# Dividing the softmax rows on VectorE instead of ScalarE, in a fused attention and mixture-of-experts kernel

**Profile.** The page is one execution under the profiler, slowest core; times in us unless marked ns, Lnnn a source line. Parts: engine busy times, 40 slices in busy tenths (PEclk is TensorE's granted clock), DMA queues, the critical chain, the costliest instruction groups (busy, mean ns, idle before and its releaser), DMA issues.

```text
span 1132.6 us, 12620 instructions
## 1 busy us (share of the span) xinstructions
PE 1078.7 (95%) x5036; PEld 512.0 (45%) x5036; DVE 659.1 (58%) x893; ACT 413.7 (37%) x522; POOL 460.9 (41%) x352
## 2 busy tenths in 40 slices
PE   7889979799999999999999999999999999999998
PEld 3545545344444444444444444444444444444443
DVE  4677866884837383738373746465545645463552
ACT  3767765533423133322423242324241423131310
POOL 3446763638262436343444344424442353322211
PEclk9999999999999999999999999999999999999999
DMA  7113001102010100210021002000201020000002
GB/s 241 38 38 112 19 1 38 38 1 75 1 43 33 38 1 1 74 38 1 1 75 38 1 1 75 5 34 1 75 1 38 1 75 1 1 1 1 10 30 110
DMA packets 22058, 39.63 MB, mean 35 GB/s; under 512 B 2672, under 2 KB 3312, under 8 KB 22000
## 3 DMA queue, kind: packets, MB, share of 16 engines
q1 hardware_dynamic: 20864, 38.29, 10.0%
q10 hardware_dynamic: 1136, 0.53, 0.2%
HBM read 34.62 MB, written 4.19 MB: 34 GB/s over the span
## 4 chain that ended last, share of the span: by engine, by line
PE 73%; DVE 19%; issue 3%; ACT 2%; POOL 1%; SPq 0%; DMA 0%; DVEq 0%; ACTq 0%; POOLq 0%
PE pair L1510 13%; PE pair L1514 13%; PE pair L1512 13%; PE pair L1581 10%; PE pair L1583 10%; PE pair L1582 10%; DVE ut L1228 7%; DVE ut L1168 5%; PE pair L1363 1%; PE pair L1404 1%; DVE nmax L934 1%; PE pair L1392 1%; PE pair L1376 1%; DVE st L946 1%; PE pair L1372 1%
## 5 line engine op out<-in xcount | busy, mean ns | idle before, releaser
L1510 PE MATMUL pair<-xoh,woh 128*128 128x512 f16 x896 | 340.4, 380 | 20.9 <-DVE ut L1168 19.4
L1514 PE MATMUL pair<-xoh,wol 128*128 128x512 f16 x896 | 340.3, 380 | 0.0
L1512 PE MATMUL pair<-xol,woh 128*128 128x512 f16 x896 | 340.2, 380 | 0.0
L1240 DVE SCALAR_TENSOR_TENSOR acc<-pair,coef,acc 128x512 f32<-128x512 f32 x128 | 96.0, 751 | 204.0 <-PE pair L1583 203.8
L1581 PE MATMUL pair<-wdh,hh 128*128 128x512 f16 x512 | 194.1, 379 | 3.2 <-DVE am_all L886 2.8
L1582 PE MATMUL pair<-wdl,hh 128*128 128x512 f16 x512 | 194.0, 379 | 0.0
L1583 PE MATMUL pair<-wdh,hl 128*128 128x512 f16 x512 | 194.0, 379 | 0.0
L1168 DVE SCALAR_TENSOR_TENSOR ut<-pair,up_coef,ut 128x1024 f32<-128x1024 f32 x80 | 102.3, 1279 | 105.0 <-PE pair L1514 105.0
L1510 PEld LDWEIGHTS pair<-xoh,woh 128*128 128x128 f16 x896 | 87.9, 98 | 132.6 <-DVE ut L1168 23.4
L552 POOL TENSOR_TENSOR hl<-ut,hh 128x1024 f16<-128x1024 f32 x48 | 104.0, 2169 | 107.1 <-ACT hh L801 107.1
L1168 DVE SCALAR_TENSOR_TENSOR gt<-pair,gt 128x1024 f32<-128x1024 f32 x80 | 97.7, 1221 | 69.8 <-PE pair L1514 68.9
(11 more groups left out here) (163 smaller groups left out, 1177.0 us busy)
## 6 DMA issues: line engine op xcount, KB each, us to landing
raw<-in_L_ffn_Wg_dram SPq DMA_DIRECT2D x8, 1024.0 KB, 5.3
raw<-in_L_ffn_Wu_dram SPq DMA_DIRECT2D x8, 1024.0 KB, 5.2
raw<-in_L_ffn_Wd_dram SPq DMA_DIRECT2D x8, 1024.0 KB, 7.4
acc<-in_x_dram SPq DMA_DIRECT2D x8, 512.0 KB, 5.2
out_dram<-acc SPq DMA_DIRECT2D x16, 256.0 KB, 2.0
ut<-in_ctx_dram SPq DMA_DIRECT2D x7, 512.0 KB, 4.0
ut<-in_ctx_dram ACTq DMA_DIRECT2D x1, 512.0 KB, 3.9
wol<-in_L_xattn_ln_gamma_dram SPq DMA_DIRECT2D x1, 256.0 KB, 6.1
```

What stands on the lines that cost most here:

```text
L1240: nc.vector.scalar_tensor_tensor(a, ps_down[d % 2], coef[:, s % 2, d:d + 1], a, ALU.mult, ALU.add) \
L1510: nc.tensor.matmul(ps[:, t], a, xoh[:, q, left, k], start=(k == 0 and not more), stop=False, skip_group_check=True)
L1512: nc.tensor.matmul(ps[:, t], a, xol[:, q, left, k], start=False, stop=False, skip_group_check=True)
L1514: last = nc.tensor.matmul(ps[:, t], b, xoh[:, q, left, k], start=False, stop=(k == 1), skip_group_check=True)
```

**Old kernel.**

- time, median of 3 runs: 1134.56 us (1134.16 to 1136.71)
- time of the profiled execution: 1134.56 us
- span of the profiled execution: 1132.6 us
- TensorE matmul, busy: 1078.7 us, 95% of the span
- VectorE, busy: 659.1 us, 58%
- GpSimd, busy: 460.9 us, 41%
- ScalarE, busy: 413.7 us, 37%
- chain that ended last: PE 73%, DVE 19%, issue 3%, ACT 2%, POOL 1%

**Task.**

```python
theta_x = einsum('ld,bdt->btl', theta_w, input2) + theta_b
phi_x   = einsum('ld,bdt->blt', phi_w, input1) + phi_b[:, None]
scores  = einsum('btl,bls->bts', theta_x, phi_x)      # 512 x 512 per block
p       = softmax(scores, axis=-1)
g_x     = einsum('ld,bdt->btl', g_w, input1) + g_b
t_x     = einsum('bts,bsl->blt', p, g_x)
h       = relu(normalised(t_x) * ln_gamma + ln_beta)  # mean and variance over the block
x       = x + tanh(g) * (einsum('ol,blt->bot', out_w, h) + out_b + input2)
...     # then LayerNorm, router, and for each expert: (silu(x Wg) * (x Wu)) Wd, summed with weights
```

**Change tried.** The four multiplications of a block by `rinv` move from ScalarE to VectorE. On ScalarE they stood at three places of a turn: one tile behind `relu`, two behind `attended`, one behind `tokens_high`. On VectorE all four stand together, right behind the reciprocal and ahead of `hidden_statistics`. Shapes, types and the buffer stay as they were (128 x 512, 32-bit, in place), and VectorE now waits for its own reciprocal.

```diff
@@ scalar engine
-            def divided(b, which):
-                for j in which:
-                    act.wait_ge(rinv_ready, b + 1)
-                    nc.scalar.activation(prob[:, j], prob[:, j], ACT.Copy, scale=rinv[:, j:j + 1]).then_inc(prob_ready, 1)
-
...
                 if i >= 2:
                     relu(i - 2)
-                divided(i, (0,))
                 if i == 1:
                     weight_scaled(0, (0,))
...
                 if i >= 1:
                     attended(i - 1)
-                divided(i, (1, 2))
                 act.wait_ge(gx_mm, i + 1)
...
                 if i >= 3:
                     tokens_high(i - 3)
-                divided(i, (3,))
                 if i == 1:
                     weight_scaled(0, (1,))
@@ vector engine
                 nc.vector.reciprocal(rinv[:], rsum[:]).then_inc(rinv_ready, 1)
+                dve.wait_ge(rinv_ready, i + 1)
+                for j in range(TT):
+                    nc.vector.tensor_scalar(prob[:, j], prob[:, j], rinv[:, j:j + 1], None, ALU.mult) \
+                        .then_inc(prob_ready, 1)
                 if i >= 1:
                     hidden_statistics(i - 1)
```

**Estimate beforehand.** Up to about 163 us VectorE, in order, carries the chain; later TensorE sets the time, without slack. Busy blocks +0.5, +2.3, +1.5, quiet +0.6, partly contended +0.5, less 1.4: about +4 us, giving 1138.0 us, range 1131.0 to 1143.0.

**Effect.** The edit cost 0.91% of the run time.

The changed kernel took 1144.8 us (median of 6 runs, 1140.91 to 1146.91), against 1134.58 us for the kernel before in the same comparison: a ratio of 1.0091, 95% interval 1.0076 to 1.0105, 10.2 us slower. The forecast was 1138.0 us, with a range up to 1143.0 us. The profiled execution took 1144.5 us, with a span of 1142.6 us, 10.0 us more than before. In 17 further executions the changed kernel took 1141.89 to 1147.11 us, median 1146.2 us, so 1144.8 us is, if anything, at the low side. All times are medians over a kernel's executions; one of 3898.8 us, in the last experiment, is left out as slow.

The account below looks back on a forecast made before the run.

Parts of the forecast that it names:

- The sign: Whole kernel: slower, with a chance of 0.55; within 0.2% had 0.27 and faster 0.18.
- the terms of the sum: Busy blocks +0.5, +2.3, +1.5 us, four quiet +0.6, one partly contended +0.5, less 1.4 of waits: about +4 us.
- the term for the four quiet blocks: Attention blocks with GpSimd quiet in VectorE's gap: each gains or loses little, about +0.2 us, together +0.6 us.
- the fifth, seventh and eighth block: GpSimd runs through VectorE's gap there, so the multiplies take 3 to 4.5 us: +0.5, +2.3 and +1.5 us.
- one more as partly contended: One attention block, not named, in which GpSimd partly contends with the multiplies on VectorE: +0.5 us.
- a gap behind the reciprocal: VectorE's wait for ScalarE's copy of the attended values, which the multiplies fill; it shrinks to about 1.7 us.
- The wait list that the forecast used: VectorE's waits for ScalarE's copy of the attended values: 19.4 us over seven blocks, 2.3 to 2.4 us in most.
- The hold-up itself: Four multiplies on VectorE take 1.9 us with GpSimd idle, 3 to 4.5 us where GpSimd runs through the gap.
- The small power operation of GpSimd: It starts with VectorE's gap and may hold the multiplies another 0.7 us.
- at most 0.7 us given back: From the fourth block on, ScalarE hands over tokens some 2 us earlier, removing at most 0.7 us of VectorE waits.
- the forecast's own row: VectorE's wait for ScalarE's copy of the attended values in the last block: 5.39 us.
- removed waits: VectorE waits in the attention stage that earlier ScalarE work takes away: 1.4 us off the sum.

Follow-up runs that it names:

- the last experiment: Against the kernel before: first block's multiplies on ScalarE, those of the other seven blocks on VectorE in the form that also sums its row; 1136.2 us, ratio 1.0019.

**Why the prediction failed.**

(Turn i is the pass of the loop that computes the scores and exponentials of block i, and its length is taken from one reciprocal of the row sums to the next.) The sign was right and the size was not: 10.2 us slower where 3.4 us were forecast (1138.0 us against 1134.6 us; the terms of the sum gave 4 us), and outside the range. The step that failed is the term for the four quiet blocks, +0.6 us together: the first four turns lost 6.2 us. The main cause is the first block, which lost 5.7 us, nearly all of it by where its multiplies stand in VectorE's order.

**The main cause was missed: the first block.** The forecast named the fifth, seventh and eighth block as busy and one more as partly contended, and counted the other four, the first one among them, at +0.6 us together, on the reasoning that VectorE has a gap behind the reciprocal into which the multiplies go. The first block has none. No earlier block's attended values exist there, and what follows the reciprocal on VectorE are the reductions for the largest value of the first expert weight, whose result TensorE needs next. Four multiplies ahead of them (3.71 us) made TensorE wait 3.79 us, and the first turn grew from 12.17 to 17.91 us. With the four multiplies of this block alone put back on ScalarE, the kernel took 1138.8 us instead of 1144.8 us; with them alone moved to VectorE, 1139.96 us against 1134.63 us. With all multiplies on VectorE, but the reductions ahead of them in the first turn, it took 1140.32 us. So the first block costs 5.3 to 6.0 of the 10 us, and its place in VectorE's order 4.5 us of them. The block was not quiet either: GpSimd runs two additions from 22.65 us on, and the multiplies took 3.71 us beside them instead of 1.67 us. The trace of the kernel before shows both: GpSimd's additions stand there from 22.75 us on for 2.51 us, and the reductions start 0.2 us behind the reciprocal, at 22.81 us, and TensorE takes up their result at 25.20 us, as soon as they end. The wait list that the forecast used began at 30 us, behind this turn, and gave a total over the seven other blocks.

**TensorE's clock was not in the sum.** In these traces a wait costs more than its length where the granted clock falls in it or behind it. In the first turn, after 3.79 us without work, the clock stood at 0.50 (1.2 GHz) for 6 us, and the first two score products took 3.09 us instead of 1.95 us. With four matmuls that nobody reads put into the wait the clock stayed at 1.00 and the turn was 2.5 us shorter, though VectorE was just as late. The Trainium skill, "TensorE: Matmul & The Clock Gate", section "HAM oscillation — how this bites in real kernels", describes the same: a wait in which TensorE drops to the lower clock and starts its next burst slow. The trace of the first turn agrees with it.

The clock falls in the kernel before too, in turn 3 after a wait of 3.09 us (0.58 and 0.57 from 82 to 86 us), so the falls that count are the added ones. In turn 2 there was none before and one after. TensorE waited 2.58 us for the mean of the hidden layer, against 1.46 us before:

```profile
60.23 0.38 PE L1474 MATMUL pair<-mvh,mean_w 128*128 128x1 f32 x2 [2.58 <-DVE mvh L974]
60.48 2.94 PE L1495 MATMUL pair<-wol,projT 128*128 128x512 f32 x4
```

The two groups behind it took 1.70 us more on the chain than at full clock (2.81 + 2.43 us against 1.82 + 1.72 us), on top of 1.1 us that VectorE was late. That is the whole +2.82 us of this turn. A smaller delay was enough for a fall: with the multiplies in the form that also sums its row, VectorE was 0.4 us late in this turn, TensorE waited 1.86 us, the clock fell and the turn still took 2.1 us more than before.

**The third block, counted as quiet, was not.** The forecast read where GpSimd's instructions stood before. It does not name its partly contended block; it is taken here as the sixth, which leaves the turns 1, 2 and 3 as quiet beside the first. In turn 2 GpSimd's subtraction waits for a cast of ScalarE, which stood behind one of the divisions. Before:

```profile
51.66 1.03 ACT L615 CAST woh<-raw 128x1024 f16<-128x1024 f32 x1
...
52.76 2.27 POOL L419 TENSOR_TENSOR wol<-raw,woh 128x512 f16<-128x512 f32 x2 [1.06 <-ACT woh L615]
```

And after, with the reciprocal at 55.68 us:

```profile
55.45 1.04 ACT L615 CAST woh<-raw 128x1024 f16<-128x1024 f32 x1
...
55.88 3.48 DVE L1072 TENSOR_SCALAR gt<-gt,rinv 128x512 f32<-128x512 f32 x4
...
56.57 2.51 POOL L419 TENSOR_TENSOR wol<-raw,woh 128x512 f16<-128x512 f32 x2
```

GpSimd used to start 1.94 us behind the reciprocal (52.76 - 50.82), clear of where the multiplies now stand, and now starts 0.89 us behind it. The freed ScalarE brought it forward into the multiplies: 3.48 us instead of 1.67 us for four. Turn 5 has the same pattern, +2.08 us where 0.5 us were forecast; there the clock stayed up, the statistics came 1.13 us later against the reciprocal, and VectorE's subtraction of two one-column means behind them was held by GpSimd and took 1.04 us instead of 0.16 us.

**The hold-up itself was read rightly.** It was forecast that four multiplies take 1.9 us alone and 3 to 4.5 us where GpSimd runs. They took 1.67 us in turns 1 and 3 and 3.48 to 3.71 us in the other six. The Trainium skill, "SBUF — State Buffer", section "Who interferes with whom", says that this operation in its two-port mode and a GpSimd instruction exclude each other for a whole instruction, and that the form which also writes out its accumulator doesn't enter that mode. The traces agree: in the summing form the multiplies took 0.74 to 0.75 us each in every turn, whatever GpSimd did, and the kernel 1139.16 us instead of 1144.8 us.

**Smaller steps.** The small power operation of GpSimd was given 0.7 us of hold-up in quiet blocks. It cost nothing: in turns 1 and 3 it ran at the same time as the multiplies, which still took 1.67 us, and it was itself stretched from 0.70 to 0.95 us. So these turns gained 0.8 and 1.6 us where the forecast had +0.2 us and at most 0.7 us given back; in turn 3 TensorE's longest wait also shrank, from 3.09 to 2.20 us. Turn 4 was forecast at +0.5 us and measured +0.53 us, turn 6 at +2.3 and measured +1.70 us. In turn 6 that is partly luck: the statistics came 1.2 us later against the reciprocal, and TensorE's clock also fell (0.56 and 0.59 from 143 to 147 us), which the forecast did not have. Turn 7 was forecast at +1.5 us, though the forecast's own row gave it a gap of 5.39 us and its own price for the multiplies was at most 4.5 us. It gave back 1.18 us: the multiplies took 3.69 us, and VectorE still waited 0.62 us for ScalarE behind them. The last four turns together lost 3.1 us where the terms gave 4.8 us less up to 1.4 us of removed waits, so this part of the sum came out by misses that cancel.

With the first block on ScalarE and the other seven in the summing form the kernel took 1136.2 us, 1.3 us over the kernel before. The order of the first turn and the hold-ups by GpSimd, each with the clock that TensorE loses behind it, are nearly all of the loss. With the first block on ScalarE in both kernels, the summing form took off 2.6 of the 4.2 us of the later blocks (1138.8 to 1136.2 us; their intervals against the kernel before overlap). How the 4.2 us divide between hold-up and clock was not isolated; the clock's part in turn 2 is 1.7 us by the trace.

**What to carry to other kernels.**

Before work goes into an engine's gap, look at every turn of the loop, the first and the last above all: a wait that a total shows for seven turns may not exist in the other one, and something that another engine needs may stand in its place. An engine that is relieved starts its followers earlier, so ask what these will now run beside. Where TensorE has to wait, count the wait and what the lower clock may make of the work behind it: here a delay of 0.4 us in one turn went with a loss of 2.1 us.

**What the runs showed of the hardware.**

- A multiply of 128x512 32-bit values by one value per partition, in place in SBUF, took 0.42 us on VectorE (four in 1.67 us) with no large GpSimd instruction beside it, and 0.72 us on ScalarE. With GpSimd running, four took 3.48 to 3.71 us. The form that also sums its row took 0.74 to 0.75 us in all 32 multiplies of its run, with and without GpSimd beside it.
- GpSimd's operation on 128x2 values did not hold these multiplies up in turns 1 and 3, but took 0.95 us beside them instead of 0.70 us. Beside its operations on 128x512 values the multiplies were slow.
- The length of TensorE's wait alone did not decide whether its granted clock fell. It fell behind waits of 1.81 us (turn 6 of the changed kernel), 1.86 us (turn 2 of the summing form) and 2.58 us, and stayed at 1.00 behind waits of 1.73 us (turn 4 of the changed kernel) and 2.31 us (turn 4 with the filled wait). A wait of 2.20 us went either way in turn 3.
- The spread of the changed kernel's runs goes mostly with the clock: two of six took 1140.9 and 1141.9 us at mean clocks of 0.994 and 0.993, four took 1144.8 to 1146.9 us at 0.988 to 0.990. One of the 17 further executions took 1144.4 us at 0.993.
